# One product of 512 columns per block to prepare the edges, the residual inside the second layer, and the output computed inside the edge stage

**Profile.** One profiled execution on the slowest core, in us unless ns is written; L12 is line 12 of the kernel. 1 busy time (PEld: TensorE's weight loads), 2 busy tenths in 40 slices (PEclk: granted clock), 3 DMA queues, 4 the chain that ended last, 5 costly groups with the idle time before them and its releaser, 6 DMA issues. The chain is left out here.

```text
span 3034.1 us, 79903 instructions
## 1 busy us (share of the span) xinstructions
PE 2727.6 (90%) x30272; PEld 2274.3 (75%) x30272; DVE 2575.6 (85%) x2853; ACT 1630.6 (54%) x2721; POOL 39.6 (1%) x50
## 2 busy tenths in 40 slices
PE   5777775799999989996879999999999999999995
PEld 3666663666666768884558888888888888888885
DVE  8999996899999866666339999999999999999997
ACT  1111111688888710002337777777777777777773
POOL 1000000000000000000000000000000000000003
PEclk8888885899999999997879999999999999999999
DMA  2000000243443468880124444444444444445443
GB/s 73 3 3 3 3 3 1 86 170 159 163 163 158 142 207 278 277 261 16 49 100 114 116 111 113 113 112 114 112 112 114 111 113 113 111 114 112 112 103 133
DMA packets 170408, 339.06 MB, mean 112 GB/s; under 512 B 34786, under 2 KB 133226, under 8 KB 170346
## 3 DMA queue, kind: packets, MB, share of 16 engines
q1 hardware_dynamic: 168474, 337.63, 38.2%
q10 hardware_dynamic: 1872, 0.59, 0.1%
HBM read 248.24 MB, written 89.92 MB: 111 GB/s over the span
## 5 line engine op out<-in xcount | busy, mean ns | idle before, releaser
L1579 PE MATMUL pD<-nega,pick 128*128 128x128 bf16 x7203 | 798.0, 220 | 9.4 <-DVE pick L1492 9.4
L1582 PE MATMUL pD<-gp,pick 128*128 128x128 bf16 x7203 | 794.9, 219 | 0.0
L1595 PE MATMUL pAg<-msg,put 128*128 128x512 f32 x2401 | 643.4, 407 | 2.4 <-DVE msg L1513 2.4
L1579 PEld LDWEIGHTS pD<-nega,pick 128*128 128x128 bf16 x7203 | 494.1, 98 | 90.7 <-issue 80.3
L1643 ACT ACTIVATE msg<-pD 128x896 fp32r<-128x896 f32 x343 | 315.7, 920 | 373.7 <-PE pD L1582 373.7
L1582 PEld LDWEIGHTS pD<-gp,pick 128*128 128x128 bf16 x7203 | 503.9, 98 | 0.0
L1595 PEld LDWEIGHTS pAg<-msg,put 128*128 128x128 f32 x2401 | 426.2, 189 | 79.7 <-issue 3.0
L1509 DVE TENSOR_TENSOR msg<-pD,msg 128x896 fp32r<-128x896 f32 x343 | 374.4, 1092 | 120.1 <-ACT msg L1643 118.3
L1500 DVE TENSOR_TENSOR put<-iotaF,slotA 128x896 fp32r<-128x896 f32 x343 | 371.5, 1083 | 0.0
L1513 DVE SCALAR_TENSOR_TENSOR msg<-pD,msg 128x896 fp32r<-128x896 f32 x343 | 370.5, 1080 | 0.0
L1235 ACT ACTIVATE b_area<-b_pA 128x1024 bf16<-128x1024 f32 (+1 forms) x364 | 310.8, 884 | 81.5 <-PE b_pA L1166 79.3
(11 more groups left out here) (198 smaller groups left out, 2555.9 us busy)
## 6 DMA issues: line engine op xcount, KB each, us to landing
pick<-slot_rows SPq DMA_DIRECT2D x686, 224.0 KB, 3.5
adj<-b_area SPq DMA_DIRECT2D x84, 896.0 KB, 3.5
g_ring<-adj SPq DMA_DIRECT2D x84, 512.0 KB, 4.5
g_ring<-adj SPq DMA_DIRECT2D x84, 384.0 KB, 4.2
outer<-h_yo SPq DMA_DIRECT2D x13, 512.0 KB, 2.6
gp<-outer SPq DMA_DIRECT2D x9, 512.0 KB, 5.3
out<-f_w SPq DMA_DIRECT2D x12, 256.0 KB, 2.3
f_yb<-outer SPq DMA_DIRECT2D x4, 512.0 KB, 5.5
```

Source lines behind the costliest of these rows:

```text
L1579: nc.tensor.matmul(pD[p][:, k, :], pick[c][:, k * P:(k + 1) * P], nega[q][:, t, :], start=t == 0, stop=False)
L1582: last = nc.tensor.matmul(pD[p][:, k, :], pick[c][:, COLS + k * P:COLS + (k + 1) * P], gp[:, c * CH + k, t, :], start=False, stop=t == 2)
L1595: last = nc.tensor.matmul(pAg[q][:, :, :, :].rearrange("p t v d -> p (t v d)"), put[p][:, k, :], msg[p][:, k, :, :, :].rearrange("p t v d ...
```

**Old kernel.**

- time, median of 3: 3036.55 us
- profiled execution: time / span: 3035.97 us / 3034.1 us
- busy: PE, DVE, ACT, POOL: 2727.6, 2575.6, 1630.6, 39.6 us
- granted TensorE clock, mean: 0.943 of full speed
- second layer, aggregation (window 960 to 1365 us): PE busy 382.20 of 405.00 us, clock 0.98
- between it and the edge stage (1400 to 1470): PE busy 46.95 of 70.00 us, clock 0.67
- edge stage (1520 to 2980): PE busy 1438.92 of 1460.00 us, clock 0.99
- after the edge stage (2980 to 3034): PE busy 27.37, DVE 37.49, POOL 28.52 of 54.00 us

**Computes.**

```
# x (6250, 128), 200000 edges (src, dst), sorted by dst; all f32
h = relu(layernorm(x))
x = x + relu(gcn(relu(gcn(h, W1, b1)), W2, b2))          # two GCN layers over the edges
h = relu(layernorm(x))
# second network; its own "dst" is src, its own "src" is dst
g = h @ W_neigh.T + b_neigh
for each edge (s, d):  new = concat(g[d], |g[s] - g[d]|) @ W_edge.T + b_edge
seg[s] = sum of new;  cnt[s] = number of edges
z = concat(h, (g + seg) / max(cnt, 1)) @ W_lin.T + b_lin
out = x + z
```

**Patch.** Four parts:

- The products that a block of h needs (W_neigh, the first half of W_lin, and two products of W_neigh with later weights) stand side by side in `Wall`, 512 columns; the biases are multiplied through the weights once, into `crow`. A block is then one matmul of 512 columns. The two results that went to DRAM stay in SBUF, in place of `hT` (`Y0`) and `dinvT` (`Y1`).
- The second normalisation runs inside this preparation: ScalarE scales x, TensorE transposes, ScalarE applies relu, TensorE multiplies.
- The residual (x plus the second layer's result) and the statistics are taken inside `gcn_block`, between the casts of the next group.
- The last stage is gone. Block a's products with `W22` and `WD`, its count, its part of the output on GpSimd and its store happen while block a+1 runs through the edge stage.

```diff
-        norm_block("n2", True)
...
+                        def back(g, p, nj):           # gcn_block, TensorE, at u == 4 of the next group
+                            pe.wait_ge(g_out, g + 1)
+                            wait(pe, g_add, g - 1)
+                            for k in range(nj):
+                                last = nc.tensor.transpose(pH[p][:, k * P:(k + 1) * P], sc[p][:, k * P:(k + 1) * P],
+                                                           ident[:, :])
...
+                        def residual(g, p, nj):       # gcn_block, VectorE, at u == 7
+                            dve.wait_ge(g_back, g + 1)
+                            nc.vector.tensor_tensor(xN[:, ds(g * G, nj), :], xN[:, ds(g * G, nj), :],
+                                                    pH[p][:, 0:nj * P].rearrange("p (k d) -> p k d", d=D),
+                                                    ALU.add).then_inc(g_add, 1)
+                        def stats(g, nj):             # at u == 9: bn_stats of each block
...
+                        def first(u):                 # preparation, VectorE, u counts pairs of blocks
+                            n = pair(u)
+                            dve.wait_ge(h_mm, u + 1)
+                            wait(dve, h_lo, u - 2)
+                            nc.vector.tensor_tensor(hv[u % 3][:, 0:n, :], pF[u % 3][:, 0:n, 0, :], bnr...)
+                            nc.vector.tensor_tensor(xN[:, 2 * u:2 * u + n, :], xN[...], pF[u % 3][:, 0:n, 1, :], ALU.add)
+                            nc.vector.tensor_tensor(Y0[:, 2 * u:2 * u + n, :], pF[u % 3][:, 0:n, 2, :], crow...)
+                        # middle(u), low(u): the two subtractions that split hv into bf16 parts
...
+                        def mul(u):                   # preparation, TensorE
+                            pe.wait_ge(h_xt, u // 2 + 1)
+                            wait(pe, h_y1, u - 2)
+                            for k in range(pair(u)):
+                                b = 2 * u + k
+                                last = nc.tensor.matmul(pF[u % 3][:, k, :, :].rearrange("p t d -> p (t d)"),
+                                                        hT[:, b * P:(b + 1) * P],
+                                                        Wall[:, :, :].rearrange("p t d -> p (t d)"),
+                                                        start=True, stop=True)
+                            last.then_inc(h_mm, 1)
+                        turn(0)
+                        for g in range(NG):
+                            if g + 1 < NG:
+                                turn(g + 1)
+                            for u in range(2 * g, min(2 * g + 2, NU)):
+                                mul(u)
...
+                        def scale(g): ...             # preparation, ScalarE: (x - mean) * rstd per block
+                        def take(g): ...              # relu of the transposed group into hT
+                        def high(u): ...              # first bf16 part
+                        def mid(u): ...               # second bf16 part
+                        def keep(u): ...              # Y1 out of PSUM
+                        for g in range(NG):
+                            if g + 1 < NG:
+                                take(g + 1)
+                            if g + 2 < NG:
+                                scale(g + 2)
+                            for u in range(2 * g, min(2 * g + 2, NU)):
+                                high(u)
+                                if u:
+                                    mid(u - 1)
+                                keep(u)
...
+                        def own_part(a, q):           # edge stage, GpSimd, 8 operations per block
+                            pool.wait_ge(e_cs, a + 1)
+                            wait(pool, e_res, a - 1)
+                            nc.gpsimd.tensor_scalar(mx[q][:, :], cnt1[q][:, :], 1.0, None, ALU.max)
+                            nc.gpsimd.tensor_scalar(has[q][:, :], cnt1[q][:, :], 1.0, None, ALU.min)
+                            nc.gpsimd.tensor_tensor(own[:, :], Y1[:, a, :], crow[:, 1, :], ALU.add)
+                            nc.gpsimd.tensor_tensor(base[q][:, :], xN[:, a, :], blr[:, :], ALU.add)
+                            nc.gpsimd.tensor_tensor(own[:, :], own[:, :], has[q][:, :].to_broadcast([P, D]), ALU.mult)
+                            nc.gpsimd.tensor_tensor(base[q][:, :], base[q][:, :], own[:, :], ALU.add)
+                            pool.wait_ge(e_rc, a + 1)
+                            nc.gpsimd.tensor_tensor(own[:, :], Y0[:, a, :], rc[q][:, :].to_broadcast([P, D]), ALU.mult)
+                            nc.gpsimd.tensor_tensor(base[q][:, :], base[q][:, :], own[:, :], ALU.add)
...
+                                if c == 1:            # edge stage, VectorE
                                     joined(a - 1, 1 - q)
+                                    degree(a - 1, 1 - q)      # tensor_reduce of 7 counts
+                                if c == 3:
+                                    scales(a - 1, 1 - q)      # reciprocal, 128x1
+                                if c == 6:
+                                    result(a - 1, 1 - q)      # pFin * rc + base
...
+                        def finish(a):                # edge stage, TensorE, at c == 5 of the next block
+                            pe.wait_ge(e_out, a + 1)
+                            wait(pe, e_res, a)
+                            for v, W in enumerate((W22, WD)):
+                                last = nc.tensor.matmul(pFin[:, 0:D], aggT[:, v, :], W[:, :], start=v == 0, stop=v == 1)
+                            last.then_inc(e_fin, 1)
...
-                    each(own_part)                    # the last stage: load outer, multiply, add, scale, store
```

More of the change, by code:

```diff
@@ L135, in gnn @@
                 wld = work[:, 8 * NT:8 * NT + 10 * D].bitcast(f32).rearrange("p (t d) -> p t d", d=D)
+                Wl2T, W12 = (work[:, 8 * NT + 10 * D + 2 * i * D:8 * NT + 10 * D + 2 * (i + 1) * D].bitcast(f32)
+                             for i in range(2))
                 pT = [ps(f"pT{i}", [P, GC], c1) for i in range(4)]
@@ L668, in _ @@
                     def _(pe):
[L669 to L686, removed]
                         def turn(g, p):
                             pe.wait_ge(n_xn, g + 1)
-                            wait(pe, n_out, g - 1 + (NG if add_hT else 0))
+                            wait(pe, n_out, g - 1)
                             for k in range(G):
@@ L978, in cast @@
                                                       ring[:, u % SLOTS, 0:n, 0:nj * P]).then_inc(g_cast, 1)
-                                if u == 1 and not (isinstance(g, int) and g == 0):
+                                if isinstance(g, int) and g == 0:
+                                    continue
+                                if u == 1:
                                     scale_sum(g - 1, 1 - p, G)
+                                if u == 7:
+                                    residual(g - 1, 1 - p, G)
+                                if u == 9:
+                                    stats(g - 1, G)
                         with dve.If(flag > 0):
@@ L983, in _ @@
                             scale_sum(NG - 1, 0, 1)
+                            residual(NG - 1, 0, 1)
+                            stats(NG - 1, 1)
+                            dve.wait_ge(g_st, NB)
                         with dve.Else():
@@ L1289, in gnn @@
[L1289 to L1295, removed]
-                with nc.Block() as block:
+                mv = sb("h_mv", [P, NB, 2], f32, ci)
@@ new lines, in gnn @@
+                std, rstd, nmr = (sb("h_" + n, [P, NB], f32, ci) for n in ("std", "rstd", "nmr"))
+                xr = [sb(f"h_xr{i}", [P, G, D], f32, ci) for i in range(2)]
+                hv = [sb(f"h_hv{i}", [P, 2, D], f32, ci) for i in range(3)]
+                pX = [ps(f"h_px{i}", [P, GC], ci) for i in range(2)]
+                pF = [ps(f"h_pf{i}", [P, 2, 4, D], ci) for i in range(3)]
+                h_mv, h_std, h_rstd, h_nmr, h_xr, h_tr, h_xt, h_mm, h_hv, h_z, h_y0, h_y1, h_hi, h_rem, h_mid, h_lo = (
+                    sem("h_" + n) for n in ("mv", "std", "rstd", "nmr", "xr", "tr", "xt", "mm", "hv", "z", "y0", "y1",
+                                            "hi", "rem", "mid", "lo"))
@@ new lines, in gnn, with blocks, pair, _ @@
+                NU = -(-NB // 2)
+                def blocks(g):
+                    return min(G, NB - g * G)
+                def pair(u):
+                    return min(2, NB - 2 * u)
+                with nc.Block() as block:
+                    @block.vector
+                    def _(dve):
+                        nc.vector.tensor_tensor(mv[:, :, 0], st[:, :, 1], st[:, :, 4], ALU.add).then_inc(h_mv, 1)
+                        nc.vector.tensor_tensor(mv[:, :, 1], st[:, :, 1], st[:, :, 4], ALU.subtract).then_inc(h_mv, 1)
```

(117 more changed lines are left out.)

483 lines of the change are left out of this document (206 added, 277 removed).

**After the run.** The edit saved 4.7% of the run time.

The kernel after takes 2893.32 us (median of four runs, 2891.55 to 2896.57), the kernel before 3036.61 us in the same comparison: ratio 0.9529, 95% interval 0.9514 to 0.9544. The forecast was 2919 us, 2888 to 2962.

What follows compares the result with a forecast made beforehand. TensorE was taken to bound the edge stage and pace the new preparation. 3036.5 - 105 (stretch) + 8 (residual) + 2 (setup) + 25 (edge stage) - 47 (last stage) = 2919 us, range 2888 to 2962.

Steps and rivals of the forecast that it cites:

- minus 105 us for this stretch: Between the second layer's aggregation and the edge stage: about 180 us was to become 75, a gain of 105 us.
- The old stretch: From 1382.5 to beyond 1559 us in the kernel before, about 180 us, VectorE, TensorE and ScalarE waiting in turn.
- The new stretch: Fused preparation before the edge stage: 65 us for 25 block pairs, some 10 us for statistics and slow-clock start.
- The pair was priced with the 1.10 us: In the fused preparation, two 512-column products per pair of blocks, 1.10 us each at the upper clock.
- TensorE, with three buffers, paces the new preparation: In the fused preparation TensorE should set the pace: 25 pairs of about 2.6 us, 65 us.
- The edge stage, forecast plus 25 us: TensorE bounds the edge stage; the last products moved in add four 0.126 us instructions, 0.5 us x 49 blocks.
- GpSimd, priced at next to nothing: Edge stage: GpSimd starts beside PSUM-reading VectorE operations, little cost; rival: stops VectorE 2.7 us per block, 132 us; slower 0.03.
- a row of four such operations: Old last stage: four VectorE operations, 1.14 us alone, took 2.59 us beside GpSimd; the sign that GpSimd can stop VectorE.
- The residual in the second layer: Adding the residual inside the second layer costs about 0.6 us of transposes per group on busy TensorE, plus 8 us.
- The setup's extra weight products: In the setup, the new weight products cost plus 2 us.
- The last stage: 47 us forecast: The stage after the edge stage, 2980 to 3034 us, shrinks to a tail of about 7 us: minus 47 us.

**Why the prediction was right, and 26 us too high.**

**The main cause.** The kernel became 143 us faster because the stretch between the second layer and the edge stage went from 194.65 to 70.26 us, 124 of the 144 us between the two profiled spans. In it the engines now work at the same time, where they waited for each other, and there is less to do. The first is shown by runs. The old preparation went in a ring: ScalarE's copy, TensorE's products, four VectorE operations, ScalarE's second part, next copy. With that one copy issued earlier, and no work taken away, the old kernel lost 37.7 us of the stretch and took 2995.69 us (ratio 0.9871, 0.9853 to 0.9889); a group went from 10.2 to 6.81 us and TensorE's granted clock from 0.84 to 1.00, so part of the 37.7 us is the higher clock that came with it. In the new kernel two parts of the order were undone alone: with one PSUM buffer in place of three the stretch is 35.7 us longer (one run), with the normalisation ahead of the products in place of under them 27 us longer. The effects overlap and need not add up.

**What the runs leave to accounting.** By the marks of the two traces 43 of the 124 us lie ahead of the preparation's first row on TensorE, 80 in the preparation and 1 in the wait for the first loads. The 43 are the residual and the statistics, which took 25.7 us alone in the old trace (1382.46 to 1408.16 us) and cost 7.3 us in the second layer, and the normalisation, which went under the products. Of the 80, cutting the ring alone gave 37.7; the other 42.6 are fewer products and a shorter end. TensorE has 6.81 us of work per group in the old kernel without the ring and 4.26 in the new one, with the normalisation's transposes in it, and the group went from 6.81 to 4.53 us: 13 x 2.3 = 30 us. No run takes products away with the ring cut, so that share is not shown.

**What is not the cause.** Cutting each product of 512 columns into four of 128 left the stretch at 71.25 us (2891.31 us in all). Leaving the old second products out, and nothing else, gained 9.4 us of the stretch (ratio 0.9967): they lay in a gap of the ring, and the clock fell to 0.69 without them.

**The forecast of minus 105 us for this stretch: direction right, size too small, and one step wrong.** Two terms were mis-sized. The old stretch was put at about 180 us; it is 194.65, because I let it end near the preparation's last rows, while TensorE works on to 1566.17 us and then waits 9.45 us for the edge stage's first loads. The new stretch was put at 75 us, 65 for 25 pairs at 2.6 us and 10 for the rest; it is 70.3, with 2.26 us per pair (57 us) and 13.7 for the rest, of which 8.4 are a wait for loads that I had not counted. The pair was priced with the 1.10 us of a row that holds a product's two passes alone; a row of eight passes took 3.60 us, not four times 1.10. The step that was wrong is that TensorE, with three buffers, paces the new preparation. It has 4.26 us of work in a group of 4.53 us and waits 0.4 us for ScalarE in each; the ring that closes in 4.53 us is one of ScalarE and VectorE, by their rows. Narrow products with 0.14 us more work per group left the period at 4.53, which agrees. That 2.6 us came as near 2.26 us as it did is in part luck: it was TensorE's price, and others set the pace.

**The clock.** In the old normalisation and in the preparation's steady groups the granted clock was 0.64 and 0.84, between the levels of 1.2 and 2.4 GHz; TensorE waited 1.6 to 2.1 us in each group of the preparation, and the first products then took 2.03 to 2.08 us. Without the ring there was no such wait, the clock was 1.00 and these products took 1.12 us. In the new preparation it is 0.95 with its start. The Trainium skill (TensorE: Matmul & The Clock Gate, What's actually happening) says that the throttled state is the default and activity releases it; the 0.84 with the waits and the 1.00 without agree. A wait alone does not settle it: with one PSUM buffer TensorE waited 1.25 to 1.69 us in every pair and the clock stayed at 0.99.

**The edge stage, forecast plus 25 us, measured plus 22.2.** TensorE is busy for 1422.5 of 1424.1 us, and the four instructions of the moved products cost 22.2 / 48 = 0.46 us per block against 0.5 forecast. ScalarE, VectorE and GpSimd hide the rest of the moved work: VectorE's idle time before the first of its message operations is 122.9 us after and 120.1 us before.

**GpSimd, priced at next to nothing: right, for half the reason.** I argued that its operations start beside VectorE operations that read PSUM, and these are not stopped. That held: VectorE's two message operations, which read PSUM, took 1091 and 1080 ns in the mean (1092 and 1080 before), and the one-hot operations on SBUF kept their 1083 ns (1082 after). But in the run that started GpSimd's part beside them, it was GpSimd that waited, 0.58 and 1.04 us for operations of 0.21 us, and VectorE lost nothing. In the old last stage it could be VectorE that waited, by the timeline of the kernel before:

```profile
3002.17 1.04 POOL L1765 TENSOR_TENSOR f_b<-gp,has 128x512 f32<-128x512 f32 x1 [7.22 <-DVE f_w L1753]
3002.64 0.72 DVE L1753 SCALAR_TENSOR_TENSOR f_w<-f_v,rcnt,f_b 128x128 f32<-128x128 f32 x1
```

I had read GpSimd's price from a row of four such operations that took 2.59 us in place of 1.14. Not all four were slowed. The first took 0.72 us in place of 0.35, beside a GpSimd operation that had started 0.47 us earlier; the second took 1.42 us beside GpSimd's next one of 1.27 us; the other two kept 0.34 us. The Trainium skill (SBUF — State Buffer, Who interferes with whom) says that for such pairs issue order decides who blocks. The one-column operations and the 0.72 us agree: there the later one was long. For the 1.42 us the two recorded starts lie within 0.01 us, VectorE's first, so the trace does not show the order.

**The small terms.** The residual in the second layer: 8 us forecast, 7.3 measured. The setup's extra weight products: 2 us forecast, nothing seen (1091.0 and 1090.7 us at the start of the aggregation). The last stage: 47 us forecast, 49.1 measured; of the tail of 7.5 us that stays, the chain of GpSimd operations for the last block (2883.30 to 2886.47 us) is the longest part, and VectorE's last operation waits for it, as the timeline of the kernel after shows:

```profile
2886.57 0.35 DVE L1639 SCALAR_TENSOR_TENSOR e_res<-pFin,e_rc,e_base 128x128 f32<-128x128 f32 x1 [2.86 <-POOL e_base L1576]
```

**What to carry to other kernels.**

Where every engine of a stage is idle for part of each group and the period is the sum of one operation from each, follow the ring from an operation back to its own next turn, and look for the link that is there only by program order: here one ScalarE copy queued behind a wait was worth 37.7 us, and products taken out of the ring's gap only 9.4 us. Then look for the next ring: in the new kernel TensorE is busiest, and still ScalarE and VectorE set the pace. Price a stage from the first product of the next stage, not from the last row of its own, and price pipelined products by a long row of them, not by the row of one alone.

**What the runs showed of the hardware.**

- VectorE and GpSimd, both reading SBUF, made each other wait. Where the starts lie apart, the later one was long: VectorE's 0.35 us operation took 0.72 us beside a GpSimd operation that was already running, and GpSimd's 0.21 us operations took 0.58 and 1.04 us beside running VectorE operations of 0.68 and 1.08 us. VectorE operations that read PSUM kept their length beside GpSimd (1091 and 1080 ns in the mean).
- At the upper clock the products of a group took 3.74 us as 32 passes of 128 columns, with as many weight loads, and 3.60 us as 8 passes of 512. The stage hid the difference (71.25 against 70.26 us).
- TensorE's gaps of 1.25 to 1.69 us in each pair of 3.64 us left the granted clock at 0.99. In the old preparation gaps of 1.6 to 2.1 us in each group of 10.2 us came with a clock of 0.84, and gaps of about 5 us, without its second products, with 0.69. What decides between them is not shown.
